# DLRM tower: layer 1 split around the next tile's pair products, and the last two tiles' layers reordered

### What is the reference?

```python
e = jnp.stack([tbl_0[ids[:, 0]], ..., tbl_25[ids[:, 25]]], axis=1)      # 512 x 26 x 128
sd = jnp.einsum('bfd,bd->bf', e, dense)
ss = jnp.einsum('bfd,bgd->bfg', e, e)
pairs = ss[:, iu, ju]                                                   # upper triangle
z = jnp.concatenate([dense, sd, pairs], axis=1)
h = jnp.concatenate([z, dense], axis=1)
h = jnp.maximum(h @ W_top1 + b_top1, 0.0)                               # 607 -> 512
h = jnp.maximum(h @ W_top2 + b_top2, 0.0)                               # 512 -> 256
y = h @ W_top3                                                          # 256 -> 1
```

### What does the change do?

The two halves of `layer1_pairs` are no longer together: the second half of tiles 0 and 1 stands between the two halves of the next tile's pair products, where layer 2 stood, and layer 2 stands after the second half. Layer 2 and layer 3 of tile 2 are placed ahead of the pair products of tile 3. Nine matmuls of `ident` by itself (their result is not used) stand between the pair products and layer 1 of tile 3. VectorE's list follows, and two small operations of tile 0 and of tile 1 change places with one-hots. The last two transpose groups of tile 0 both follow the fifth look-up.

```diff
+    BUSY = 9
-    AFTER = [[0], [1], [2], [3], [4], [5]]
+    AFTER = [[0], [1], [2], [3], [4, 5], []]
...
 (VectorE)
             for k in range(NF):
+                if k == NF - 1:
+                    lone_product_of(0)
                 one_hots(k)
                 split_low(k)
             dense_of(0)
-            lone_product_of(0)
...
             pairs_out(0, 1)
-            dense_of(1)
-            lone_product_of(1)
             one_hots(8)
             split_low(8)
+            lone_product_of(1)
+            dense_of(1)
+
+            pairs_out(1, 0)
             h1_out(0)
-
-            pairs_out(1, 0)
             slots_out(2, 0)
+            pairs_out(1, 1)
             h2_out(0)
-            pairs_out(1, 1)
             dense_of(2)
             lone_product_of(2)
             y_out_of(0)
+
+            pairs_out(2, 0)
             h1_out(1)
-
-            pairs_out(2, 0)
             slots_out(3, 0)
+            pairs_out(2, 1)
             h2_out(1)
-            pairs_out(2, 1)
             dense_of(3)
             lone_product_of(3)
             y_out_of(1)
             h1_out(2)
+            h2_out(2)
+            y_out_of(2)
 
             pairs_out(3, 0)
             pairs_out(3, 1)
-            h2_out(2)
-            y_out_of(2)
             h1_out(3)
...
 (TensorE)
+            def busy(n, into):
+
+                for _ in range(n):
+                    nc.tensor.matmul(into, ident[:], ident[:], start=True, stop=True)
...
             transposes(1, 4)
-            layer1_pairs(0, 1)
 
             grams(1, 0)
             transposes(2, 0)
+            layer1_pairs(0, 1)
+            grams(1, 1)
+            transposes(2, 1)
             layer2(0, (0,))
             layer2(0, (1,))
-            grams(1, 1)
-            transposes(2, 1)
             layer1_dense(1)
             transposes(2, 2)
+            layer1_pairs(1, 0)
             layer3(0)
-            layer1_pairs(1, 0)
             transposes(2, 3)
             transposes(2, 4)
-            layer1_pairs(1, 1)
 
             grams(2, 0)
             transposes(3, 0)
+            layer1_pairs(1, 1)
+            grams(2, 1)
+            transposes(3, 1)
             layer2(1, (0,))
             layer2(1, (1,))
-            grams(2, 1)
-            transposes(3, 1)
             layer1_dense(2)
             transposes(3, 2)
+            layer1_pairs(2, 0)
             layer3(1)
-            layer1_pairs(2, 0)
             layer1_pairs(2, 1)
             transposes(3, 3)
+            layer2(2, (0,))
+            layer2(2, (1,))
             transposes(3, 4)
+            layer3(2)
 
             grams(3, 0)
             layer1_dense(3)
             grams(3, 1)
-            layer2(2, (0,))
-            layer2(2, (1,))
+            busy(BUSY, tp[0][:, 0])
             layer1_pairs(3, 0)
-            layer3(2)
             layer1_pairs(3, 1)
             layer2(3, (0, 1))
             layer3(3)
```

### What does the profiler show before the change?

The page is one execution under the profiler, slowest core; times in us unless marked ns, Lnnn a source line. Parts: engine busy times, 40 slices in busy tenths (PEclk is TensorE's granted clock), DMA queues, the critical chain, the costliest instruction groups (busy, mean ns, idle before and its releaser), DMA issues.

```text
span 118.5 us, 3631 instructions
## 1 busy us (share of the span) xinstructions
PE 99.8 (84%) x1482; PEld 81.5 (69%) x1482; DVE 78.9 (67%) x217; ACT 68.4 (58%) x168; POOL 70.9 (60%) x80
## 2 busy tenths in 40 slices
PE   4478899979998699798969999399997695795992
PEld 4155587557676388797858898189885693695890
DVE  3399999999999999999950189911499601757111
ACT  5973399975946708999407084925348515744101
POOL 3777777767777777877777777677777600000000
PEclk9999999999999999999999999999999999999999
DMA  3999999873657997212212112122121100000000
GB/s 63 292 237 243 246 203 224 192 167 89 183 154 202 226 232 191 57 44 66 50 44 66 50 48 68 44 65 54 48 72 46 44 22 0 6 6 0 0 6 1
DMA packets 6078, 12.00 MB, mean 101 GB/s; under 512 B 2525, under 2 KB 3041, under 8 KB 6046
## 3 DMA queue, kind: packets, MB, share of 16 engines
q1 hardware_dynamic: 3772, 7.10, 24.6%
q0 software_dynamic: 2272, 4.66, 15.9%
q10 hardware_dynamic: 18, 0.02, 0.1%
HBM read 11.62 MB, written 0.00 MB: 98 GB/s over the span
## 4 chain that ended last, share of the span: by engine, by line
DVE 53%; PE 28%; issue 12%; ACT 5%; ACTq 1%; DVEq 0%
DVE one_hot L547 29%; PE mlp L753 14%; DVE pairs L395 10%; DVE pairs L390 5%; PE gram L726 4%; DVE hot_part L556 4%; PE gram L718 2%; ACT w_pair L475 2%; DVE vecT L592 2%; PE gram L698 2%; PE tp L667 2%; PE tp L768 2%; DVE vecT L595 1%; ACT vecT L435 1%; PE mlp L740 1%
## 5 line engine op out<-in xcount | busy, mean ns | idle before, releaser
L333 POOL DMA_INDIRECT emb<-in_tbl,ids_sb x71 | 70.0, 986 | 22.4 <-issue 20.7
L698 PE MATMUL gram<-one_hot,hot_part 125*128 125x512 f32 (+1 forms) x152 | 37.9, 396 | 2.7 <-DVE hot_part L556 1.9
L547 DVE TENSOR_SCALAR one_hot<-hot_rel 125x512 fp32r<-125x512 f16 (+1 forms) x76 | 33.3, 438 | 4.2 <-ACT hot_rel L407 1.9
L698 PEld LDWEIGHTS gram<-one_hot,hot_part 125*128 125x128 f32 x152 | 27.9, 195 | 10.7 <-DVE hot_part L556 4.4
L753 PE MATMUL mlp<-pairs,w_pair 128*128 128x128 f32 x160 | 19.4, 278 | 5.5 <-DVE pairs L395 5.5
L753 PEld LDWEIGHTS mlp<-pairs,w_pair 128*128 128x128 f32 x160 | 18.4, 192 | 6.6 <-issue 6.6
L435 ACT COPY vecT<-tp 128x384 f32<-128x384 f32 (+3 forms) x25 | 17.7, 798 | 0.1
L395 DVE COPY pairs<-gram 27x80 f32<-27x80 f32 x64 | 15.4, 241 | 1.0
L419 ACT CAST hot_part<-hot_tab 125x1024 fp32r<-125x1024 f32 (+2 forms) x9 | 9.5, 1053 | 10.1 <-PE gram L698 6.6
L425 ACT COPY vecT<-gram 128x512 f32<-128x512 f32 (+1 forms) x11 | 11.2, 1064 | 7.0 <-PE gram L698 7.0
L726 PE MATMUL gram<-vecT 128*32 128x26 f32 x896 | 12.2, 194 | 3.5 <-ACT vecT L435 2.2
(11 more groups left out here) (46 smaller groups left out, 55.2 us busy)
## 6 DMA issues: line engine op xcount, KB each, us to landing
hot_tab<-in_tbl SPq DMA_DIRECT2D x7, 448.0 KB
emb<-in_tbl,ids_sb POOLq DMA_INDIRECT x71, 2.7
hot_tab<-in_tbl SPq DMA_DIRECT2D x2, 560.0 KB
w_dense<-in_W_top SPq DMA_DIRECT2D x2, 256.0 KB
w<-in_W_top SPq DMA_DIRECT2D x1, 512.0 KB
hot_tab<-in_tbl SPq DMA_DIRECT2D x7, 52.0 KB
dense<-in_r_dense_features SPq DMA_DIRECT2D x1, 256.0 KB, 8.4
hot_tab<-in_tbl SPq DMA_DIRECT2D x2, 65.0 KB
```

What stands on the lines that cost most here:

```text
L333: nc.gpsimd.indirect_dma_start(emb[:, t % 2, COLD.index(f), :], None, tables[f], bass.IndirectOffsetOnAxis(ids_sb[:, t, f:f + 1], 0)).then ...
L547: nc.vector.tensor_scalar(one_hot_of(k, c), hot_rel[:, k % RELS, 0:wide(k)], float(c), None, ALU.is_equal).then_inc(one_hot_set, 1)
L698: last = nc.tensor.matmul(hot_psum(k), hot_part[:, k % 2, part, c, :], one_hot_of(k, c), start=(part, c) == steps[0], stop=(part, c) == st ...
```

### How long did it take before?

| | |
|---|---|
| time, median of 3 runs | 123.99 us (123.72 to 124.59) |
| profiled execution, its own time | 120.75 us |
| its span in the profile | 118.5 us |
| TensorE matmul busy | 99.8 us (84%) |
| VectorE busy | 78.9 us (67%) |
| ScalarE busy | 68.4 us (58%) |
| GpSimd busy | 70.9 us (60%) |
| chain that ended last | VectorE 53%, TensorE 28%, issue 12%, ScalarE 5% |
| granted TensorE clock | 0.9 or more of full speed in each of 40 slices |

### What was expected?

From tile 1 on the kernel was taken as bound by TensorE and its waits. Waits -1.7, early exchange -0.5, layers put on the path +2.5, layer 3 out of the tail -0.5: -0.2 us, so 123.8 us, range 122.6 to 124.9.

### Did it help?

The kernel now needs 2.2% more time.

| | before | after |
|---|---|---|
| time, median of 20 runs each | 121.94 us (119.81 to 126.25) | 123.98 us (122.06 to 126.50) |
| ratio, 95% interval | | 1.0217 (1.0164 to 1.0271) |
| profiled execution, its own time | 120.75 us | 125.09 us |
| its span | 118.5 us | 123.0 us |
| mean granted clock of that span | 1.000 | 0.986 |

The kernel became slower, by some 2 to 2.6 us. The ratio is formed from undisturbed executions alone, so it is not the quotient of the two medians. The 123.8 us that were forecast lie next to the measured 123.98, but only because the 20 runs put the kernel before at 121.94 and not at the 123.99 of its first three: the forecast was a gain of 0.2, and the change lost 2.

The account below looks back on a forecast made before the run.

Parts of the forecast that it names:

- three stand-stills of TensorE: TensorE waits: 1.93 and 1.89 us ahead of layer 1 of tiles 1 and 2, 1.20 ahead of tile 3's pair products.
- the clock was full everywhere: Granted clock was 0.9 or more in every slice, so the idle matmuls, in a 3.1 us pause, cost and bring nothing.
- the work on the path: Layers 2 (1.95 to 2.05 us) and 3 (0.5) of tile 2 run before tile 3's pair products: 2.5 us more.
- Layer 3 out of the tail: Layer 3 of tile 2 (0.60 us) leaves the tail: 0.5 us back.
- the waits: TensorE's waits ahead of layer 1 and the pair products: 3.3 us instead of 5.0, a gain of 1.7.
- the early exchange: Two VectorE operations (0.26 and 0.40 us, overlapping) leave the path ahead of the last look-up: 0.5 us gain.
- The case named for a loss: Ahead of tile 3's pair products, uncovered copies and layer 2's output add 1.2 us: 125.0 us; slower by over 1% 0.15.

### Why was the prediction wrong?

The change lost about 2 us (ratio 1.0217, 1.0164 to 1.0271), the forecast was a gain of 0.2. The main cause is the tail, tile 2's layers 2 and 3 ahead of tile 3's pair products. With these put back and the idle matmuls, which only filled the pause that they left, taken out, and the rest of the change kept, the kernel took 120.77 us instead of 123.98. The kernel with the whole change except the idle matmuls took 126.31 us on the same chip, and it differs from the one at 120.77 in the place of the two layers alone. The tail costs in three ways, of which the forecast had one.

**Missing: the gap in the instruction stream.** The forecast named three stand-stills of TensorE, 5.0 us in all; the trace of the kernel before shows a further one, 0.67 us put down to "issue", and the forecast had no term for it. The 20 records of layers 2 and 3, moved ahead, shift all the instructions behind them (a record is one matmul pass in the trace). TensorE ran out of loaded instructions at record 123 of 128 of tile 3's fast pair products, no longer five records behind the slow dense matmuls, and the gap grew from 0.67 to 2.05 us: 1.4 us. The pair products of a tile's half pass in 1.3 us. In the seven kernels with such a gap in tile 3's products, TensorE went on 2.3 to 2.7 us after a 16 KB packet of instructions was moved, so the gap is what is left of this time when the loaded work ends: 0.5 us of work after the change, 1.7 before it. With the four dense matmuls put inside the products, and nothing else changed, the gap was 0.52 us and the ratio to the kernel before 1.010 instead of 1.022; with nine idle matmuls set in the old kernel's pauses, so that the shift was there and no layer moved, the gap vanished, since the load then lay ahead of a wait of 1.2 us. Both show that the place in the stream decides.

**Missing: the granted clock.** The forecast said that the clock was full everywhere and so the idle matmuls bring nothing. That was read from a kernel in which layer 2 filled the last pause. In the profiled run after the change the clock fell to half in the microsecond behind the gap, and the dense matmuls and the second half of the products took 4.63 us; with the dense matmuls inside the products the same work took 3.10 us at full clock (1.09 and 2.01). Thirteen of 20 runs had a lower clock somewhere, and their median lies 1.3 us above that of the other seven. That the gap itself brings the clock down is argued from the order of the two and from the three kernels with a gap of 2 us or more in tile 3's products, which all show the drop behind it, while those with a gap under 1 us do not. The gaps in tile 0's products point the same way: behind the two longest, 1.98 and 2.27 us, the next 20 look-up records took 5.3 us, behind the six of 0.64 to 1.80 us they took 3.7. But length alone does not decide: with idle matmuls in the old kernel's pauses the clock fell once behind a wait of 1.15 us, the like of which passed without a drop in the others. The cause was not isolated. Without the nine idle matmuls the time was 126.31 us, and layer 1 of tile 3 took 6.33 us instead of 4.70: they hold the clock in the pause that the change has emptied, and only make good what the change took away.

**Right: the work on the path.** Layers 2 and 3 of tile 2 were put at 2.5 us and took 2.65 (2.05 and 0.60). Layer 2 was free before, in the pause of 3.2 us between the pair products and layer 1 of tile 3; layer 3 stood between the halves of that layer 1. Layer 3 out of the tail gave back 0.7 (layer 1 of tile 3 from start to end in 4.54 us instead of 5.26), forecast 0.5.

**Right: the waits.** The forecast had 0.2 us twice ahead of layer 1, 1.25 twice ahead of the pair products and 0.4 for tile 3, in all 3.3 us; measured were 0.54, 0, 1.22, 1.20 and 0.42, in all 3.4. The 0 is in part luck: a gap of 0.48 us put down to "issue" in tile 2's second products stood ahead of it, and in two kernels with the same order up to there and no such gap the wait was 0.49 and 0.22 us. The parting of layer 1, the largest part of the diff, only trades one wait for another: by itself it measured 1.0016 (0.9963 to 1.0070).

**Mis-sized: the early exchange.** Two VectorE operations off the path ahead of the last look-up were to give 0.5 us. From the end of VectorE's last operation for the eighth table to the last step of the ninth it is 12.5 us instead of 12.7: 0.2 us. The two operations and the ten one-hots behind them had taken 4.6 us together (54.73 to 59.34 us), the ten one-hots alone now take 4.4 (56.32 to 60.73).

So from the last step of the last look-up to tile 3's products it was 40.1 us instead of 39.1, about the +0.8 of those terms; and the tail, forecast 0.5 shorter, was 2.1 longer (20.65 instead of 18.53): 1.4 more for the gap and 1.5 for the clock, 0.7 less for layer 3. The profiled pair shows a further 1.4 us ahead of that last step, which makes its difference 4.5 us where the medians differ by 2.0. Nothing ties this to the change: the conversion of the eighth hot table began at 44.67 us in the trace of before and at 46.97 after, but at 46.34, 46.53 and 46.93 in three kernels that keep the old early order, and at 42.93, 45.13 and 46.26 in three that have the new one. In seven of these eight traces the conversion waits for its table's load.

The case named for a loss (uncovered copies and a wait for layer 2's output, 125.0 us) was not what happened: that wait was 0.42 us, and no wait for copies stood ahead of tile 3's products.

### What carries over to other kernels?

A long unrolled TensorE program can run out of instructions where many short matmuls follow each other, as here for 2.05 us. Idle time put down to "issue" in the middle of such a run is the sign, and it belongs in the sum: moved or added work shifts the stream for all that follows, and a slow matmul or an unavoidable wait should lie beside the load. Work that fills a pause is free there and here also kept the clock up (layer 1 in 4.70 instead of 6.33 us behind a pause of some 3.2 us); ask what becomes of the pause before you take it away. Where the sum comes to a few tenths of a microsecond, three runs of the kernel before are too few: here their median was 2 us off that of twenty.

### What did the runs show that was not expected?

Nine matmuls whose result nobody uses made the kernel before faster, by a ratio of 0.9856 (0.9763 to 0.9949). An issue gap of 0.67 us in the products of tile 3 was gone, only because the instructions behind stood elsewhere; this explains 0.7 to 1.0 of the some 1.7 us in that ratio; the cause of the rest, perhaps the clock, is not shown. The gap in the second half of tile 0's products was 0.64 us in the trace of before and 1.38, 2.27, 1.21, 1.98, 1.80, 1.45 and 1.10 in the seven others, though the instructions stand at the same place there (61 records, then the gap). Its length may depend on what else the DMA engines carry: the profile puts their share at 1.0 or above from 38 to 46 us before and after, and near 0 around the gap in tile 3's products. That link was not tested.
